# A rebuilt passage list, attention turned through DRAM, and down weights scaled by GpSimd

**Profiler page.** How to read it: one execution, slowest core, us unless ns; L and a number is a source line. 1 busy time by engine, 2 the same in 40 slices (tenths; PEclk the granted TensorE clock), 3 DMA queues, 4 the chain that set the end, 5 groups by cost and what they waited for, 6 DMA issues and landing times.

```text
span 632.3 us, 11887 instructions
## 1 busy us (share of the span) xinstructions
PE 611.9 (97%) x4401; PEld 386.7 (61%) x4401; DVE 436.3 (69%) x776; ACT 221.2 (35%) x438; POOL 330.6 (52%) x337
## 2 busy tenths in 40 slices
PE   5999999999999999999799999999999999999996
PEld 4776787768867787667655464455654555544444
DVE  4868866886778777887987855678456775565434
ACT  6344331343034312467425611157201472113310
POOL 4179675869576965847743232442324521346333
PEclk9999999999999999999799999999999999999999
DMA  6703312321215114342082145420453000520001
GB/s 204 196 19 102 101 35 100 116 83 45 104 27 168 37 65 120 101 114 56 24 187 40 19 67 101 133 50 14 67 102 122 28 0 1 100 66 34 0 1 66
DMA packets 96927, 47.63 MB, mean 75 GB/s; under 512 B 71808, under 2 KB 80768, under 8 KB 96896
## 3 DMA queue, kind: packets, MB, share of 16 engines
q1 hardware_dynamic: 95696, 46.69, 27.9%
q10 hardware_dynamic: 1200, 0.53, 0.3%
HBM read 35.68 MB, written 11.53 MB: 75 GB/s over the span
## 4 chain that ended last, share of the span: by engine, by line
PE 87%; DVE 4%; ACT 3%; POOL 3%; DMA 1%; issue 1%; SPq 0%; POOLq 0%; DVEq 0%; ACTq 0%
PE bank L881 25%; PE bank L1442 13%; PE bank L895 13%; PE bank L796 8%; PE bank L1453 7%; PE bank L1540 6%; PE bank L1402 3%; PE bank L1478 2%; PE bank L1407 2%; PE bank L811 1%; PE bank L1462 1%; DMA xy<-in_x_dram 1%; PE bank L1423 1%; PE bank L1488 1%; PE bank L1505 1%
## 5 line engine op out<-in xcount | busy, mean ns | idle before, releaser
L881 PE MATMUL bank<-x2t_hi,wgu 128*128 128x512 f16 x384 | 145.7, 379 | 0.0
L881 PE MATMUL bank<-x2t_lo,wgu 128*128 128x512 f16 x384 | 145.5, 379 | 0.0
L665 POOL TENSOR_TENSOR fu_lo<-fu,fu_hi 128x512 f16<-128x512 f32 x48 | 56.1, 1169 | 122.1 <-ACT fu_hi L756 122.0
L895 PE MATMUL bank<-wdn,fu_hi 128*128 128x512 bf16 (+1 forms) x204 | 73.5, 367 | 0.0
L895 PE MATMUL bank<-wdn,fu_lo 128*128 128x512 bf16 (+1 forms) x204 | 73.5, 366 | 0.0
L1280 POOL TENSOR_TENSOR rs<-ss_e,neg_half 128x16 f32<-128x16 f32 x16 | 48.5, 3034 | 40.5 <-DVE ss_e L1678 40.5
L762 ACT ACTIVATE th<-bank,tanh_scale 128x512 f32<-128x512 f32 x48 | 32.9, 686 | 103.1 <-PE bank L881 103.0
L881 PEld LDWEIGHTS bank<-x2t_hi,wgu 128*128 128x128 f16 x384 | 37.5, 98 | 47.1 <-issue 3.8
L881 PEld LDWEIGHTS bank<-x2t_lo,wgu 128*128 128x128 f16 x384 | 37.6, 98 | 42.8
L1257 POOL TENSOR_TENSOR raw<-raw,magic 128x512 f32<-128x512 f32 x36 | 50.8, 1411 | 12.6 <-DVE magic L1621 12.6
L1065 DVE SCALAR_TENSOR_TENSOR tu<-th,bank 128x512 f32<-128x512 f32 x48 | 32.7, 681 | 22.6 <-ACT th L762 22.6
(11 more groups left out here) (214 smaller groups left out, 1399.6 us busy)
## 6 DMA issues: line engine op xcount, KB each, us to landing
xy<-in_x_dram SPq DMA_DIRECT2D x32, 256.0 KB, 4.2
x_scratch<-xy SPq DMA_DIRECT2D x16, 256.0 KB, 2.8
x1n<-x_scratch SPq DMA_DIRECT2D x16, 256.0 KB, 3.9
out_dram<-y SPq DMA_DIRECT2D x16, 256.0 KB, 2.0
raw<-in_L_ffn_gate_w_dram SPq DMA_DIRECT2D x12, 256.0 KB, 2.7
raw<-in_L_ffn_up_w_dram SPq DMA_DIRECT2D x12, 256.0 KB, 2.9
raw<-in_L_ffn_down_w_dram SPq DMA_DIRECT2D x12, 256.0 KB, 2.6
x1b<-x_scratch SPq DMA_DIRECT2D x48, 64.0 KB, 2.5
```

What stands on the lines that cost most here:

```text
L665: nc.gpsimd.tensor_tensor(fu_lo[:, f, :], fu[:, f % 2, :], fu_hi[:, f, :], ALU.subtract).then_inc(flo_done, 1)
L881: mm = nc.tensor.matmul(bank[first_bank + f % 2][:], wgu[:, w, k, f * P:(f + 1) * P], xt[:, k, :], start=(k + q == 0), stop=(k == K - 1 an ...
L895: mm = nc.tensor.matmul(bank[4 + t % 2 + h][:, cols], fa[:, f, t * P:(t + 1) * P], wdn[:, f, cols], start=(f + q == 0), stop=(f == FT - 1 ...
```

**Starting point.**

- median of 3 runs: 633.73 us (633.55 to 634.65)
- the profiled execution: 634.36 us, span 632.3 us
- TensorE busy: 611.9 us, 97%
- VectorE, GpSimd, ScalarE busy: 436.3, 330.6, 221.2 us
- mean granted clock of TensorE: 0.989
- DMA: 47.63 MB, mean 75 GB/s
- chain that ended last: 87% on TensorE

**Reference program.**

```python
def _L0_xattn_ref(teacher_logits, teacher_features, Wq, bq, Wk, bk):
    query = jnp.einsum('bnc,dc->bnd', teacher_features, Wq) + bq
    key = jnp.einsum('bnc,dc->bnd', teacher_features, Wk) + bk
    energy = jnp.einsum('bnd,bmd->bnm', query, key)
    attention = jax.nn.softmax(energy, axis=-1)
    x_m = jnp.einsum('bln,bmn->blm', teacher_logits, attention)
    return x_m
...
    def _quantized_matmul(x, w, scale):
        wq = w.astype(jnp.float8_e4m3fn).astype(x.dtype)
        y = jnp.einsum('bsi,io->bso', x, wq)
        return y * scale
    gate = jax.nn.silu(_quantized_matmul(x, gate_w, gate_scale))
    up = _quantized_matmul(x, up_w, up_scale)
    fuse = gate * up
    return _quantized_matmul(fuse, down_w, down_scale)
x = _layernorm(x + _L0_attn_ref(x, L0_attn_log_decay, ...), axis=-1)
x = _layernorm(x + _L0_xattn_ref(x, ctx_1024, ...), axis=-1)
x = _layernorm(x + _L0_ffn_ref(x, ...), axis=-1)
```

**Modification.** The passage list takes the four x_m products apart and puts pieces of the output product, squares and turns between them; the squares are all on ScalarE. The last two weight pieces and the norms of the last attention batch move behind it, the norms into tiles 0 to 2 and 9 to 11 of the first feed-forward batch. For batches 1 to 3 the attention is stored to DRAM in blocks and loaded back, and VectorE turns 32x32 blocks, in place of TensorE transposes. Context turns move to the last down tile of the batch before; the high and low parts of the context are made at tile 0, and the query, key and energy stages come a tile or two sooner. GpSimd scales the down weights in the first batch, in place of VectorE.

```diff
-                    ("X", "x1t", 0, 1), ("values", b, g, 2), ("values", b, g, 3), ("gated", b, g),
+                    ("X", "x1t", 0, 1), ("values", b, g, 2), ("values", b, g, 3), ("gated", b, g), ("X", "squares", 0),
                     ("X", "x1t_lo", 0, 1), ("X", "en", 2, 3), ("norm_factors", b, g), ("prep", b, 5), ("out_part", b, 0),
                     ("X", "x1t", 2, 3), ("out_part", b, 1), ("X", "soft", 2, 3), ("X", "x1t_lo", 2, 3),
-                    ("X", "at", 0, 1), ("X", "at", 2, 3), ("out_part", b, 2), ("X", "xm_ps", 0),
-                    ("turned_back", b, g), ("ot_hi", b, g), ("ot_lo", b, g), ("prep", b, 6),
-                    ("out", b, 0), ("X", "squares", 0), ("X", "xm_x2", 0), ("stats", b, 0), ("prep", b, 7), ("prep", b, 8),
-                    ("out", b, 1), ("stats", b, 1), ("norm", b, 0), ("X", "squares", 1), ("X", "xm", 1),
-                    ("X", "squares", 2), ("X", "xm", 2), ("X", "squares", 3), ("X", "xm", 3),
-                    ("out", b, 2), ("stats", b, 2), ("norm", b, 1), ("X", "x2t", 0, 1), ("X", "norms"), ("X", "x2t", 2, 3),
-                    ("out", b, 3), ("X", "scales"), ("stats", b, 3), ("norm", b, 2), ("norm", b, 3)]
+                    ("X", "at", 0, 1), ("X", "at", 2, 3), ("out_part", b, 2), ("X", "xm_ps", 0), ("X", "squares", 1),
+                    ("turned_back", b, g), ("ot_hi", b, g), ("ot_lo", b, g), ("prep", b, 6), ("X", "squares", 2),
+                    ("X", "xm_ps", 1), ("X", "xm_x2", 0), ("X", "xm_x2", 1), ("out", b, 0),
+                    ("X", "xm_ps", 2), ("X", "xm_x2", 2), ("X", "x2t", 0), ("X", "squares", 3), ("out", b, 1),
+                    ("X", "xm_ps", 3), ("X", "xm_x2", 3), ("X", "x2t", 1), ("X", "squares", 4), ("out", b, 2),
+                    ("X", "x2t", 2), ("X", "squares", 5), ("out", b, 3), ("X", "x2t", 3), ("X", "norms"),
+                    ("prep", b, 7), ("prep", b, 8), ("X", "scales"), ("X", "next_ctx_turn")]
+
+            LAST_X1 = {0: [("stats", 0)], 1: [("norm", 0), ("stats", 1)], 2: [("norm", 1)], 9: [("stats", 2)],
+                       10: [("norm", 2), ("stats", 3)], 11: [("norm", 3)]}
...
-            SQ_ACT = 4
...
+            SQ_PARTS = (0, 1, 3, 12, 16, 20, SQ)
...
-            X_STAGES = [[], [("ctx_turn",)], [("ctx",)], [("qk",), ("x1_turn", 0)],
-                        [("en", 0, 1), ("soft", 0, 1), ("x1_turn", 1), ("x1t", 0)], [("x1_turn", 2), ("x1t", 1)],
-                        [("en", 2, 3), ("soft", 2, 3), ("x1_turn", 3), ("x1t", 2)], [("at", 0, 1), ("x1t", 3)], [("at", 2, 3)],
+            X_STAGES = [[("ctx",)], [], [("qk",), ("x1_turn", 0)], [("en", 0, 1), ("soft", 0, 1), ("x1_turn", 1), ("x1t", 0)],
+                        [("en", 2, 3), ("soft", 2, 3), ("x1_turn", 2), ("x1t", 1)], [("x1_turn", 3), ("x1t", 2)],
+                        [("at_turn", 0), ("at_turn", 1), ("at", 0, 1), ("x1t", 3)], [("at_turn", 2), ("at_turn", 3), ("at", 2, 3)], [],
                         [("xm", 0)], [("xm", 1)], [("xm", 2), ("xm", 3)], [("x2_turn", 0), ("x2_turn", 1), ("x2t", 0, 1)],
-                        [("x2_turn", 2), ("x2_turn", 3), ("x2t", 2, 3)], [], []]
+                        [("x2_turn", 2), ("x2_turn", 3), ("x2t", 2, 3)], [("next_ctx_turn",)], []]
...
+                def turn_att(b):
+                    if b > 1:
+                        sp.wait_ge(x2t_done, C * b)
+                    for pair in ((0, 1), (2, 3)):
+                        for m in pair:
+                            sp.wait_ge(att_done, b * C + m + 1)
+                            store_blocks(m, att, att_rows, att_stored)
+                        for m in pair:
+                            load_blocks(b, m, att_cols, att_stored, att_loaded, 16)
...
-                    elif st[0] == "squares":
-                        pool.wait_ge(og_done, 1 + B * G)
-                        dst, w = sq_piece(st[1])
-                        nc.gpsimd.tensor_tensor(dst, w, w, ALU.mult).then_inc(sq_pool, 1)
...
+                    if i == 0 and f == 0:
+                        pool.wait_ge(prep_done, 1 + B * PREP)
                     pool.wait_ge(fhi_done, i * FT + f + 1)
                     nc.gpsimd.tensor_tensor(fu_lo[:, f, :], fu[:, f % 2, :], fu_hi[:, f, :], ALU.subtract
                                             ).then_inc(flo_done, 1)
+                    if i == 0:
+                        pool.wait_ge(scales_done, 2)
+                        nc.gpsimd.tensor_tensor(wdn[:, f, :], wdn[:, f, :], back[:, f:f + 1].to_broadcast([P, D]), ALU.mult
+                                                ).then_inc(wdn_done, 1)
...
                     elif st[0] == "squares":
                         act.wait_ge(og_done, 1 + B * G)
-                        for n in range(*share(SQ_ACT, SQ, st[1])):
+                        act.wait_ge(prep_done, 1 + (B - 1) * PREP + 6)
+                        for n in range(SQ_PARTS[st[1]], SQ_PARTS[st[1] + 1]):
                             dst, w = sq_piece(n)
-                            if n >= FT - 1:
+                            if n >= SQ_LATE:
                                 act.wait_ge(ot_done, B * G)
-                            act.wait_ge(prep_done, 1 + (B - 1) * PREP + 6 if n < SQ_RAW else 1 + B * PREP)
                             nc.scalar.activation(dst, w, ACT.Square).then_inc(sq_act, 1)
...
+                    elif st[0] == "at" and not first_x(b):
+                        for m in st[1:]:
+                            cols = slice(m * P, (m + 1) * P)
+                            act.wait_ge(at_turned, C * (b - 1) + m + 1)
+                            nc.scalar.activation(att_hi[:, :, cols], tb[:, :, cols], ACT.Copy).then_inc(xhi_done, 1)
...
-                    elif st[0] == "at":
+                    elif st[0] == "at" and first_x(b):
                         for m in st[1:]:
                             pe.wait_ge(att_done, C * b + m + 1)
                             turn(b, AT + m, lambda k: att[:, m, k * P:(k + 1) * P], range(K))
...
+                    elif st[0] == "at_turn":
+                        m = st[1]
+                        cols = slice(m * P, (m + 1) * P)
+                        dve.wait_ge(att_loaded[m], 16 * b)
+                        nc.vector.transpose(tb[:, :, cols], tb[:, :, cols]).then_inc(at_turned, 1)
...
-                    if i == 0:
-                        nc.vector.tensor_scalar(wdn[:, f, :], wdn[:, f, :], back[:, f:f + 1], None, ALU.mult
-                                                ).then_inc(wdn_done, 1)
```

More of the change, by code:

```diff
@@ L65 @@
 XP_FIRST = 24
-XP_LATER = 14
+XP_LATER = 10
 PREP = 9
@@ L79, in build @@
     x1_dram = nc.dram_tensor("x1_scratch", (B * C, P, D), F32, kind="Internal").ap()
+    att_dram = nc.dram_tensor("att_scratch", (C, K, J, HD, J, HD), F32, kind="Internal").ap()
+    att_rows = att_dram.rearrange("t k q s r e -> t r s (k q) e")
+    att_cols = att_dram.rearrange("t k q s r e -> t (q s) k (r e)")
     x2_dram = nc.dram_tensor("x2_scratch", (C, K, J, HD, J, HD), F32, kind="Internal").ap()
@@ L356, in run_loads @@
                         second_ctx()
-                    elif st == ("X", "x2t", 2, 3):
+                    elif st == ("X", "x2t", 3):
                         second_x1()
@@ L360, in run_loads @@
                         stage(*st)
-                loop()
+                loop(stage)
         with ExitStack() as ph:
@@ L397, in build @@
             th, tu, fu = s2("th", [P, 2, N]), s2("tu", [P, 2, N]), s2("fu", [P, 2, N])
[L398 to L399 removed]
             x1b = s2("x1b", [P, K, N])
             tb = s2("tb", [P, K, N])
+            down_b = s2("down_b", [P, D])
+            y3 = s2("y3", [P, C, D])
             xw_loaded, cn_loaded = sem("xw_loaded"), sem("cn_loaded")
@@ L408, in build @@
             const2, norms_done = sem("const2"), sem("norms_done")
-            sq_pool, sq_act = sem("sq_pool"), sem("sq_act")
+            sq_act = sem("sq_act")
             sc_step, sqrt_done, scales_done, wdn_done = sem("sc_step"), sem("sqrt_done"), sem("scales_done"), sem("wdn_done")
             x1b_loaded = [sem(f"x1b{k}_loaded") for k in range(K)]
+            att_stored = [sem(f"att{t}_stored") for t in range(C)]
+            att_loaded = [sem(f"att{t}_loaded") for t in range(C)]
+            at_turned, at_done = sem("at_turned"), sem("at_done")
             x2_stored = [sem(f"x2{t}_stored") for t in range(C)]
@@ L428, in build, with xm_use, x2t_use @@
             SQ = 2 * 3 * K
-            SQ_ACT = 4
[L430 to L434, removed]
+            SQ_LATE = SQ - 4
+            SQ_PARTS = (0, 1, 3, 12, 16, 20, SQ)
             def sq_piece(n):
-                n = SQ_ORDER[n]
                 i, f4, k = n // (3 * K), n // K % 3, n % K
-                dst = (fu_hi, fu_lo)[n // FT][:, n % FT, :].bitcast(BF16)
+                if n < FT - 1:
+                    dst = fu_hi[:, n, :].bitcast(BF16)
+                elif n < FT + 7:
+                    m = n - (FT - 1)
```

(81 more changed lines are left out.)

15 lines of the change are left out of this document (8 added, 7 removed).

**Forecast.** TensorE was taken to bound the kernel from tile 0 of the first feed-forward batch to the last batch. 633.7 - 5.2 + 1 + 3.5 gave 633.0 us; with some delay hidden, 632.5 us was likeliest, between 627 and 638.

**After the run.** New time over old: 1.0049, so close to no change.

| | before | after |
|---|---|---|
| median | 633.74 us (633.55 to 634.65, 7 runs) | 637.17 us (635.23 to 638.25, 7 runs) |
| ratio to before, 95% interval | 1 | 1.0049 (1.0034 to 1.0064) |
| span of the profiled execution | 632.3 us | 636.2 us |
| TensorE busy | 611.9 us | 607.8 us |
| DMA | 47.63 MB, mean 75 GB/s | 53.93 MB, mean 85 GB/s |

The account below looks back on a forecast made before the run.

Parts of the forecast that it names:

- The turns by TensorE: Attention turns in the feed-forward batches: two pieces of 0.87 us a batch go away for three batches, 5.2 us in all.
- The 1 us of new waits: Two batches together: attention blocks cross DRAM, are turned by VectorE and stand two to three tiles behind the softmax.
- The first square on ScalarE: Passage: waiting for the sixth weight piece, it delays exponentials some 8.8 us; tile 0 comes at about 323.3 us, 3.5 us later.
- 20 us of work and 2.5 us for the clock: Passage: estimated remaining work and half-clock cost after the first x_m product at about 300.6 us, giving tile 0 at about 323.3 us.
- no net gain: First feed-forward batch: VectorE gives weight scaling to GpSimd but gets statistics and norms; scale factors come only as tile 0 begins.
- the sum of 633.0 us: Whole kernel: 633.7 us less 5.2 for turns, plus 1 for new waits and 3.5 for the later tile 0.
- The full lists may hide some of the delay: Passage: other listed work may cover part of the delay, so the likeliest time was put at 632.5 us, not 633.0.
- The feared half clock through all four x_m products: Passage: strongest way to end slower, the clock staying at half, with more waits at the turned blocks: 638 us; slower 0.31.

**Why the prediction was wrong.**

It forecast 632.5 us, a little faster; 637.17 us was measured, half a per cent slower, and inside the range that was given. The kernel got slower mainly by one wait that the prediction saw and priced; the sign came out wrong by a term of the first feed-forward batch that it put at nothing.

**The turns by TensorE: right.** Taking them away was put at two times 0.87 us a batch. The second and third batches each became 1.7 us shorter (80.86 to 79.15 us and 80.87 to 79.15 us). The 1 us of new waits that was counted against it did not come: TensorE was idle for 0.1 us of each of these batches.

**The first square on ScalarE: right, and the main cause.** The change puts one 0.63 us square ahead of the exponentials of two query tiles, and it waits for a weight piece that GpSimd ends some 9 us later. The prediction put the exponentials 8.8 us later and tile 0 of the first batch at about 323.3 us. Measured were 9.38 us of waiting on ScalarE, 7.67 us of idle TensorE, a half clock behind it, and tile 0 at 324.0 us, against 319.7 us before. With the square alone moved behind the first x_m product the kernel took 628.74 us, 1% faster than before the change and 8.4 us faster than with it; with the wait alone put into the kernel before, that took 644.09 us, 9.6 us more than without. The new list needs less time than the old one (tile 0 at 313.9 us once the square is moved); the square's place hid that gain and more.

That the forecast of tile 0 came so near is in part luck. It put the first x_m product at about 300.6 us, and then 20 us of work and 2.5 us for the clock, neither worked out from a row (and 323.1 us by their sum). The first x_m product came at 302.53 us: the stretch from the exponentials to it took 8.0 us in place of 6.7 us, at half clock. From there to tile 0 it was 21.5 us at full clock. So the first part was 1.9 us too small (0.69 us of it was there before the changed list) and the rest 1 us too large.

**The first batch, "no net gain": the step that failed.** The sum let the first batch be 1.7 us shorter, like the others, since VectorE gives the weight scaling away and gets statistics and norms. It became 2.95 us longer, 85.74 us for 82.79 us, 4.7 us from the forecast, and that turned the sign: the sum of 633.0 us would have been 637.7 us. The prediction saw that the scale factors come only as tile 0 begins, but put no price on the last two weight pieces, 2.6 us each on GpSimd, which the change moves from the passage to the same place. There they stretched three 0.17 us operations of the scale factors to 0.92 to 1.23 us, TensorE waited 3.74 us for the first fused tile (the product of gate and up), and its next 16 matmuls took 5.3 us in place of 3.5 us, most of them at half clock. With these two pieces alone moved back into the passage, the first batch took 81.8 us and the kernel 634.02 us, as long as before the change. When GpSimd only held the pieces until the factors were done, the kernel took 636.70 us: the first wait shrank to 0.99 us, others came in its place, and the batch took 84.8 us. So the pieces cost time at both places in the first tiles where they were tried; how they lead to each of the later waits was not shown.

The Trainium skill, in "SBUF — State Buffer" under "Who interferes with whom", says that a VectorE `tensor_scalar` in a two-port mode and a GpSimd instruction exclude each other, and that the one that comes second waits for the whole of the other. The trace agrees: the operation that began at 328.19 us ended at 329.42 us, within 0.03 us of the end of GpSimd's piece (328.13 us and 1.26 us), and those beside no piece took 0.17 us. It does not agree for every GpSimd instruction: while GpSimd's power of 128x12 numbers was under way (2.52 us from 325.64 us), three VectorE `tensor_scalar`s of 128x512 began and ended, at 0.42 to 0.43 us each, where one took 1.39 us beside a weight piece in the kernel before.

**"The full lists may hide some of the delay" by 0.5 us: wrong.** The passage lost 3.67 us, against 3.5 us forecast without any hiding. The feared half clock through all four x_m products did not come either: it was gone by 302 us, before the first of them began at 302.53 us.

The stages add up: 0.69 us before the changed list, which varies from trace to trace, 3.67 us in the passage and 2.95 us in the first batch, less 1.71 and 1.72 us, are the 3.9 us between the two spans.

What stays open is how much of the two gains one list can have. With the square moved and the two pieces in the passage the kernel took 628.09 us, no better than with the square moved alone (628.74 us): the first batch was 5 us shorter, but the pieces, in the shorter passage, put tile 0 at 318.4 us in place of 313.9 us. Another place for them in the passage was not tried, nor one behind the first tiles.

**What to carry to other kernels.**

In a list that every engine walks in order, an item's price is its wait, not its work: a 0.63 us square stood 9.38 us at the head of ScalarE's queue, and what stood behind it was the path. For each item that moves up, look in the trace for when its last input ends, and for what stands behind it on the same engine. And work that moves out of a stage has to be priced where it lands: 5.2 us of pieces on GpSimd cost 3 us more in the first tiles, where VectorE was busy for 8.19 of 9 us, than in a passage that had holes. The price belongs to the place as it is at the time: once the square was moved and the passage shorter, the same pieces cost about as much in it as in the first tiles.

**What the runs showed of the hardware.**

Twelve numbers to a partition can take VectorE 1.23 us in place of 0.17 us when a 512-wide GpSimd operation is under way; a reciprocal of the same size took 0.23 us both beside a piece and without one.

After the 3.74 us wait in the first batch, TensorE's first four matmuls still ran at full speed (0.22 us from one start to the next) before the clock went to half; with the square moved, behind a wait of 3.75 us, they ran at half speed from the first (0.40 us to the next start). The waits of 0.99 and 1.59 us with the pieces held until the factors were done left the clock at 1.00. With the pieces alone moved into the passage the half clock came at tile 0 (0.43 us from start to start, at 324.17 us), 6 us behind a wait of 1.88 us; between them lay the last output product at full speed, turns and the 96 one-column products of the sums. In the changed kernel, with a wait of 1.07 us at that place and the same work behind it, tile 0 began at full speed. The Trainium skill, in "TensorE: Matmul & The Clock Gate" under "HAM oscillation — how this bites in real kernels", describes waits behind which the next matmuls start at the slow clock. The 7.67 us wait agrees with it, with 0.50 granted from 292 to 300 us. A half clock 6 us behind a wait of 1.88 us is not the case that it describes, and no run here shows what brought it.
